# A third score bank and undivided value products in the main loop of a two-layer attention kernel

## The chip, the cores and the metric

The kernel runs on one core of a Trainium2 chip. The metric is the device time of one execution in microseconds (us), lower is better; the number to be predicted is the median of the runs of the changed kernel. Engines are named as the profile names them: PE (TensorE, matmuls; PEld are its weight loads), ACT (ScalarE), DVE (VectorE), POOL (GpSimd) and SP (SyncE, which issues most DMAs here).

## The reference

Two sequences of 1024 tokens with 128 features pass through two blocks, each an attention followed by a small dense layer, all with layer norm in front and a residual added behind:

```python
x = L0_attn_a_x                                            # (2, 1024, 128)
x = x + attn_a(_layernorm(x), Wq, bq, Wk, bk, Wv, bv, Wo, bo)   # 16 heads of 8, 4 key/value heads, rotary, causal
x = x + ffn(_layernorm(x), kernel, bias, a, b)                  # y = x @ int4(kernel) + bias + (x @ a) @ b
x = x + attn_b(_layernorm(x), ...)                              # 16 heads of 8, rotary, causal, own softmax
x = x + ffn(_layernorm(x), kernel, bias, a, b)
# in both attentions:
scores = einsum('bhqd,bhkd->bhqk', q, k) / sqrt(8); scores = where(causal, scores, -inf)
ctx = einsum('bhqk,bhkd->bhqd', softmax(scores), v)
```

## The kernel before, in words

The 32 pairs of sequence and head of a layer are worked on in **groups** of four heads (J = 4): 8 groups in a layer, 16 in all, numbered 0 to 15 here (`N` in the code). Sequence 0 of layer 0 is groups 0 to 3, sequence 1 is groups 4 to 7, and layer 1 is groups 8 to 15. Scores are computed transposed, keys on the partitions and queries along the free axis, so that exp of the scores can go straight into the value product. For exp to be safe, the maximum over the keys has to be known for each query beforehand. So the score matmuls run twice: a first time to take row maxima (queries on the partitions, `max_scores`, L1012), and, one group later, a second time with the maxima folded in as three extra rows of the contraction (L1004).

The main loop (from L978 on PE, and the same double loop on each engine) runs over N = -1 to 16, and for each N over 12 **steps** t: eight key tiles for the second half of the queries (t = 0 to 7), then four for the first half (t = 8 to 11). The widths of the steps are 512 queries for t = 0 to 4 and 8, 384 for 5 and 9, 256 for 6 and 10 and 128 for 7 and 11. In step t of loop N the PE issues, for each head j of the four, one score matmul of group N and one maximum matmul of group N + 1; ACT takes exp of each score bank (L646), DVE reduces each maximum bank (L845 on the diagonal, L850 off it), POOL sets masked probabilities to zero on the diagonal tiles (L539), and two steps later (`PV_LAG`) the PE multiplies the probabilities with the values (`product`, L953). A value product has 32 output rows for each head, so that the four heads stand side by side in the four column quarters of the array, and works in f32; each of its matmuls shows as two in the trace. Before the change a step's product is issued in two halves of half the step's width, after j = 1 and after j = 3.

PSUM has eight banks of 512 f32 columns. Before: three for the maxima (ring `M_RING`), two for the scores (ring `S_RING`: score e waits until exp of e - 2 is done), one that accumulates the value products, one for side work (`X_BANK`) and one for transposes (`T_BANK`).

In every loop there are four transposes at the ends of steps: of the split maxima (`transpose_parts`, L923, t = 1 and 8; DVE copies them out in L753 and SP sends them by four DMAs into the rows of qg that the scores read) and of the finished context (`transpose_ctx`, L931, t = 3 and 10; ACT has copied the accumulator out in L614 at t = 1 and 9, DVE divides by the sums in L762 to L769 a step after the transpose). **Side work** is everything else on a chunk of 512 tokens: transposing the attention output (attn_T), output projection (o), layer-norm transpose (ffn_ln_T, ln_T), dense layer (ffn), and k, q and v of the next layer. The table `SIDE`, filled by `place_side`, says at which step each of these eight starts on the PE; all other engines take their part at fixed distances from it (ACT or DVE empty the bank one step later; SP swaps halves of q or k two steps later and writes the finished parts to DRAM eleven steps later, POOL works 4, 5, 8 and 10 steps later). Side work lies in groups 4 and 5, 8 and 9, 12 and 13, in the lead-in N = -1, and in the tail N = 16.

[...] The DMAs that bring q and k of group N + 2 stand on SP at t = 8 of loop N, in front of the maxima of group N + 1 (t = 9), and wait until the parts of that layer and sequence have been written (`spilled`). That wait is met long before, except for the first group of a sequence of layer 1 (groups 8 and 12, loaded in loops 6 and 10).

## Time and profile before

| what | value |
|---|---|
| median of 3 runs | 631.33 us (628.29 to 631.45) |
| the profiled execution | 629.72 us, span 628.0 us |
| PE busy | 571.4 us, 91% of the span |
| DVE busy | 485.1 us, 77% |
| ACT busy | 396.5 us, 63% |
| POOL busy | 240.5 us, 38% |

The page of the profile divides the span into 40 slices; the PE is busy for nine tenths or nearly all of each slice from about 68 us, where loop 0 begins, to about 580 us, where loop 15 begins. Loop 15 has no maxima to compute, and the tail from 604 us on is a chain of short pieces. Engine busy times overlap, so that they don't add up to the span.

### The profile page before, as it was taken

What the parts mean: (1) busy time and instruction counts of PE and PEld (TensorE: products, weight loads), DVE (VectorE), ACT (ScalarE), POOL (GpSimd) and SP (SyncE); (2) the same over time, 40 slices, a digit from 0 to 9 for tenths busy, and PEclk for the clock granted to TensorE, in tenths of its full rate; (3) what the DMA queues carried; (4) which work ended last, traced back from release to release, by engine and by line L of the source; (5) the groups of instructions that cost most, each with busy time, mean ns of one, the idle gap of its engine ahead of it and who ended that gap; (6) DMA issues with size and microseconds to landing.
All of it is one profiled execution on the core that took longest, in us unless ns stands there. A gap on an engine that the chain in (4) does not pass through costs nothing.

```text
span 628.0 us, 14284 instructions
## 1 busy us (share of the span) xinstructions
PE 571.4 (91%) x5194; PEld 239.8 (38%) x5194; DVE 485.1 (77%) x1657; ACT 396.5 (63%) x909; POOL 240.5 (38%) x419
## 2 busy tenths in 40 slices
PE   3347999999999999999899999999899999999965
PEld 2212333343334444343334344333334353434234
DVE  6978888888888878888788878878688878888023
ACT  1302677676767676877667676777567767676941
POOL 6126952222222363884122353884213250313122
PEclk9758899999999999999999999999899999999995
DMA  6252121101010103022120203121220202100001
GB/s 195 101 161 50 45 86 41 49 2 49 3 49 3 49 2 83 19 69 73 57 77 3 77 2 87 44 70 56 73 77 2 77 21 58 38 3 3 2 1 33
DMA packets 17525, 31.24 MB, mean 50 GB/s; under 512 B 2192, under 2 KB 12976, under 8 KB 15472
## 3 DMA queue, kind: packets, MB, share of 16 engines
q1 hardware_dynamic: 16480, 29.07, 15.6%
q10 hardware_dynamic: 976, 1.27, 0.7%
q8 instruction: 41, 0.67, 0.5%
q14 instruction: 28, 0.23, 0.1%
HBM read 19.45 MB, written 7.34 MB: 43 GB/s over the span
## 4 chain that ended last, share of the span: by engine, by line
PE 74%; ACT 8%; DVE 6%; DMA 4%; POOL 3%; SPq 2%; issue 2%; ACTq 0%; POOLq 0%; DVEq 0%
PE bank L953 24%; PE bank L1004 22%; PE bank L1012 16%; ACT probs L646 4%; PE bank L875 3%; PE bank L931 3%; PE bank L869 2%; PE bank L916 2%; DMA scratch_q<-qk_parts 1%; DMA qg<-top_partsT 1%; ACT xn L573 1%; ACT ctxT L614 1%; DMA kg<-scratch_k 1%; PE bank L923 1%; DVE masked L845 1%
## 5 line engine op out<-in xcount | busy, mean ns | idle before, releaser
L646 ACT ACTIVATE probs<-bank 128x512 f32<-128x512 f32 (+3 forms) x768 | 337.6, 491 | 156.8 <-PE bank L1004 154.4
L845 DVE CUSTOM_DVE_ANT_0 masked<-bank,causal 128x256 bf16<-128x256 f32 (+3 forms) x512 | 228.2, 486 | 68.0 <-PE bank L1012 66.0
L1012 PE MATMUL bank<-kg,qg 125*128 125x512 bf16 (+3 forms) x768 | 246.3, 335 | 22.2 <-DMA kg<-scratch_k 17.9
L1004 PE MATMUL bank<-qg,kg 128*128 128x512 bf16 (+3 forms) x768 | 243.7, 333 | 8.0 <-DMA qg<-top_partsT 4.2
L953 PE MATMUL bank<-probs,vg 128*32 128x256 f32 (+3 forms) x3072 | 204.1, 338 | 3.4 <-ACT ctxT L614 1.1
L850 DVE TENSOR_REDUCE top_lo<-bank 128x1 f32<-128x512 f32 x256 | 163.5, 683 | 28.2 <-PE bank L1012 28.0
L539 POOL TENSOR_SCALAR_AFFINE_SELECT probs<-probs 128x512 f32<-128x512 f32 x128 | 81.8, 639 | 266.4 <-ACT probs L646 266.4
L1004 PEld LDWEIGHTS bank<-qg,kg 128*128 128x128 bf16 x768 | 72.1, 97 | 146.1 <-ACT probs L646 106.4
L953 PEld LDWEIGHTS bank<-probs,vg 128*32 128x32 f32 x3072 | 60.6, 108 | 124.7 <-issue 94.5
L1012 PEld LDWEIGHTS bank<-kg,qg 125*128 125x128 bf16 x768 | 75.8, 99 | 63.7 <-issue 23.1
L845 DVE DVE_READ_ACCUMULATOR2_ANT top<- 128x1 f32 x512 | 41.8, 82 | 0.0
L297 POOL TENSOR_TENSOR rot<-rot,turn 128x512 f32<-128x512 f32 x24 | 30.1, 1274 | 5.3 <-DMA rot<-rot 5.3
L427 POOL TENSOR_SCALAR rstd<-mean_var 128x4 f32<-128x4 f32 x16 | 3.7, 232 | 71.4 <-DVE mean_var L664 71.2
L555 ACT COPY xnT<-bank 128x512 f32<-128x512 f32 x16 | 9.4, 588 | 29.8 <-PE bank L869 29.8
L446 POOL TENSOR_TENSOR x_sb<-x_sb,rows_sb 128x512 f32<-128x512 f32 x16 | 20.3, 1273 | 9.6 <-DMA rot<-rot 7.1
L869 PE MATMUL bank<-ident,xn 128*128 128x128 f32 x64 | 12.5, 328 | 10.7 <-DVE xn L674 10.7
L931 PE MATMUL bank<-ident,ctxT 128*128 128x128 f32 x128 | 21.0, 286 | 0.0
L614 ACT COPY ctxT<-bank 128x512 f32<-128x512 f32 x32 | 19.2, 601 | 1.7 <-PE bank L953 1.7
L875 PE MATMUL bank<-weights,xnT 128*128 128x128 f32 (+1 forms) x128 | 18.3, 290 | 2.1 <-ACT xnT L598 2.1
L762 DVE TENSOR_SCALAR den<-bank 128x16 f32<-128x16 f32 x32 | 5.3, 167 | 18.7 <-PE bank L931 18.7
L916 PE MATMUL bank<-xnT,weights 128*128 128x512 f32 x32 | 18.8, 671 | 1.1 <-DVE v_all L710 0.8
L573 ACT ACTIVATE xn<-x_sb,shift,rstd 128x128 f32<-128x128 f32 x40 | 19.7, 492 | 0.0
(69 smaller groups left out, 353.7 us busy)
## 6 DMA issues: line engine op xcount, KB each, us to landing
qg<-scratch_q SPq DMA_DIRECT2D x48, 192.0 KB
kg<-scratch_k SPq DMA_DIRECT2D x24, 192.0 KB
scratch_k<-qk_parts SPq DMA_DIRECT2D x8, 384.0 KB, 2.6
scratch_q<-qk_parts SPq DMA_DIRECT2D x8, 384.0 KB, 3.0
rot<-rot SPq DMA_DIRECT2D x24, 128.0 KB, 2.3
turn<-in_tables SPq DMA_DIRECT2D x2, 1024.0 KB, 9.4
qg<-top_partsT SPq DMA_DIRECT2D x128, 3.0 KB
x_sb<-in_x SPq DMA_DIRECT2D x4, 256.0 KB, 7.1
```

The lines of the kernel that those rows point to most:

```text
L297: ns.tensor_tensor(rot[:, h, s, a, :], rot[:, h, s, a, :], turn[:, l, a, ts], ALU.mult).then_inc(turned[s], 1)
L539: nc.gpsimd.affine_select(out=p, in_=p, compare_op=ALU.is_ge, fill=0.0, base=0, pattern=[[0, J], [1, P]], channel_multiplier=-1).then_inc( ...
L573: ins = nc.scalar.activation(xn[:, n, :], x_sb[:, n, :], ACT.Identity, scale=rstd[:, site, n:n + 1], bias=shift[:, site, n:n + 1])
L646: nc.scalar.activation(probs[u % P_RING][:, j, 0:width(t)], bank[score_bank(e)[0]][:, 0:width(t)], ACT.Exp, scale=SCALE).then_inc(exp_done, 1)
L845: nc.vector.tensor_tensor_reduce(masked[:, m % M_RING, 0:w], bank[MAX_BANK + m % M_RING][:, 0:w], causal[:, CHUNK - w:CHUNK], 1.0, LOWEST, ...
L850: nc.vector.tensor_reduce(dst[:, T, j:j + 1], bank[MAX_BANK + m % M_RING][:, 0:w], AX.X, ALU.max).then_inc(max_done, 1)
L875: ins = nc.tensor.matmul(bank[b][:, n * t:n * (t + 1)], xnT[:, i, P * t:P * (t + 1)], w, start=True, stop=True)
L916: nc.tensor.matmul(bank[b][:, :], weight(l, kind), xnT[:, i, :], start=True, stop=True).then_inc(proj[s], 1)
L931: ins = nc.tensor.transpose(bank[T_BANK][:, P * t:P * (t + 1)], ctxT[c][:, P * t:P * (t + 1)], ident[:, :])
L953: ins = nc.tensor.matmul(bank[O_BANK][VW * j:VW * (j + 1), q0:q0 + w], vg[G % BUFS][:, kt, jk, :], probs[u % P_RING][:, j, p0:p0 + w], sta ...
L1004: nc.tensor.matmul(bank[sbank][:, 0:w], kg[k][:, jk, P * kt:P * (kt + 1)], qg[k][:, j, q0:q0 + w], start=True, stop=True).then_inc(scores, 1)
L1012: nc.tensor.matmul(bank[MAX_BANK + m % M_RING][:, 0:mw], qg[k1][0:MAX_ROW, j, P * T:P * (T + 1)], kg[k1][0:MAX_ROW, jk, key:key + mw], sta ...
```

## The change

The three score banks use the bank that the transposes had; transposes and side work share one bank, `X_BANK`. A step's value product is one block of four matmuls of the step's full width, after j = 3; in the tail it stands after j = 1. The transposes and the side work move from the end of a step into its middle, after j = 1. Their bank is emptied at the end of the same step (ACT or DVE, after j = 3) instead of during the next. The context is divided a step earlier on DVE. Side work has new steps.

```diff
-S_RING = 2
+S_RING = 3
...
-    place_side(GPB * (_b + 1), 0, 1, _first, (0, 1, 5, 6), (10, 11, 12, 15))
-    place_side(GPB * (_b + 1), 0, 1, _second, (7, 8, 13, 14), (18, 19, 20, 22))
...
+    place_side(GPB * (_b + 1), 0, 1, _first, (0, 2, 6, 7), (12, 14, 16, 17))
+    place_side(GPB * (_b + 1), 0, 1, _second, (4, 5, 9, 11), (18, 19, 21, 23))
...
+PARTS_AT, CTX_AT = (8, 1), (10, 3)
...
-        MAX_BANK, S_BANK, O_BANK, X_BANK, T_BANK = 0, M_RING, 5, 6, 7
-        assert S_RING == 2 and J % S_RING == 0
+        MAX_BANK, S_BANK, O_BANK, X_BANK = 0, M_RING, 6, 7
+        assert S_RING == 3 and PER % S_RING == 0
...
@@ scalar, side @@
-                if j != 1:
-                    return
-                kind, l, i = SIDE.get(u - 1, (None, None, None))
+                kind, l, i = SIDE.get(u, (None, None, None)) if j == J - 1 else (None, None, None)
                 if kind in QK:
                     add_qk_bias(l, i, QK.index(kind), X_BANK)
...
@@ vector, main loop @@
-                    if t == 2 and 0 <= N < GROUPS:
-                        copy_parts(N, 0)
-                    if t == 9 and N + 1 < GROUPS:
-                        copy_parts(N + 1, 1)
...
+                        if j == J - 1 and t == PARTS_AT[1] and 0 <= N < GROUPS:
+                            copy_parts(N, 0)
+                        if j == J - 1 and t == PARTS_AT[0] and N + 1 < GROUPS:
+                            copy_parts(N + 1, 1)
+                        if j == J - 1 and t == CTX_AT[1] and 0 < N < GROUPS:
+                            finish_ctx(N - 1, 0)
+                        if j == J - 1 and t == CTX_AT[0] and 0 <= N < GROUPS:
+                            finish_ctx(N, 1)
...
@@ tensor, product @@
-                w = width(t) // 2
-                q0, p0 = CHUNK - width(t) + half * w, half * w
+                w = width(t)
...
-                    ins = nc.tensor.matmul(bank[O_BANK][VW * j:VW * (j + 1), q0:q0 + w], vg[G % BUFS][:, kt, jk, :],
-                                           probs[u % P_RING][:, j, p0:p0 + w], start=(t == C_STEPS[c][0] and half == 0),
-                                           stop=(t == C_STEPS[c][-1] and half == 1))
-                if half == 1:
-                    ins.then_inc(pv_done, 1)
+                    ins = nc.tensor.matmul(bank[O_BANK][VW * j:VW * (j + 1), CHUNK - w:CHUNK], vg[G % BUFS][:, kt, jk, :],
+                                           probs[u % P_RING][:, j, 0:w], start=(t == C_STEPS[c][0]), stop=(t == C_STEPS[c][-1]))
+                ins.then_inc(pv_done, 1)
...
@@ tensor, main loop @@
-                        if j % 2 == 1 and PV_LAG <= u < GROUPS * NSTEP + PV_LAG:
-                            product(u - PV_LAG, j // 2)
-                    for at, G, cc, transpose in ((1, N, 0, transpose_parts), (3, N - 1, 0, transpose_ctx),
-                                                 (8, N + 1, 1, transpose_parts), (10, N, 1, transpose_ctx)):
-                        if t == at and 0 <= G < GROUPS:
-                            pe.wait_ge(*t_left)
-                            t_left = transpose(G, cc)
-                    if u in SIDE:
-                        b = side_bank(u)
-                        pe.wait_ge(*x_left[b])
-                        x_left[b] = use(*SIDE[u], b)
+                        if j == 1:
+                            if N == GROUPS and u < GROUPS * NSTEP + PV_LAG:
+                                product(u - PV_LAG)
+                            for at, G, cc, transpose in ((PARTS_AT[1], N, 0, transpose_parts), (CTX_AT[1], N - 1, 0, transpose_ctx),
+                                                         (PARTS_AT[0], N + 1, 1, transpose_parts), (CTX_AT[0], N, 1, transpose_ctx)):
+                                if t == at and 0 <= G < GROUPS:
+                                    pe.wait_ge(*x_left[X_BANK])
+                                    x_left[X_BANK] = transpose(G, cc)
+                            if u in SIDE:
+                                b = side_bank(u)
+                                pe.wait_ge(*x_left[b])
+                                x_left[b] = use(*SIDE[u], b)
+                    if PV_LAG <= u < GROUPS * NSTEP:
+                        product(u - PV_LAG)
```

How the PE's own row of instructions changes is seen in step 10 of loop 1, whose scores have 256 columns. L1004 are the scores, L1012 the maxima, L953 the value products of step 8, L931 the transposes of the context. Before:

```order
L1004 MATMUL bank3<-qg1,kg1 128x256
L1012 MATMUL bank1<-kg2,qg2 128x256
L1004 MATMUL bank4<-qg1,kg1 128x256
L1012 MATMUL bank2<-kg2,qg2 128x256
L953 MATMUL bank5<-probs0,vg1 32x256 x4
L1004 MATMUL bank3<-qg1,kg1 128x256
L1012 MATMUL bank0<-kg2,qg2 128x256
L1004 MATMUL bank4<-qg1,kg1 128x256
L1012 MATMUL bank1<-kg2,qg2 128x256
L953 MATMUL bank5<-probs0,vg1 32x256 x4
L931 MATMUL bank7<-ident,ctxT1 128x128 x4
```

In the changed kernel the same step (L1008 scores, L1016 maxima, L960 products, L939 transposes of the context):

```order
L1008 MATMUL bank4<-qg1,kg1 128x256
L1016 MATMUL bank1<-kg2,qg2 128x256
L1008 MATMUL bank5<-qg1,kg1 128x256
L1016 MATMUL bank2<-kg2,qg2 128x256
L939 MATMUL bank7<-ident,ctxT1 128x128 x4
L1008 MATMUL bank3<-qg1,kg1 128x256
L1016 MATMUL bank0<-kg2,qg2 128x256
L1008 MATMUL bank4<-qg1,kg1 128x256
L1016 MATMUL bank1<-kg2,qg2 128x256
L960 MATMUL bank6<-probs0,vg1 32x512 x4
```

The two blocks of value products have become one of double width at the end, and the transposes have moved in front of the second pair of heads.

The new steps of the side work also move POOL's part of it. In loop 6 POOL finishes the parts of k and q of the second chunk (L312, which makes `part2`), between the masks of steps 5, 6 and 7 (AFFINE_SELECT on probs1, probs2 and probs3). Before:

```order
L312 TENSOR_TENSOR qk_parts<-rot,qk_parts 128x512 [waits part1_k]
L539 AFFINE_SELECT probs1<-probs1 128x4x128 [waits exp_done]
L312 TENSOR_TENSOR qk_parts<-rot,qk_parts 128x512 [waits part1_q]
L539 AFFINE_SELECT probs2<-probs2 128x4x128 [waits exp_done]
L539 AFFINE_SELECT probs3<-probs3 128x4x128 [waits exp_done]
```

In the changed kernel (L316 is what was L312, L311 the difference that precedes it, L543 the mask):

```order
L311 TENSOR_TENSOR rot<-rot,qk_parts 128x512 [waits part0_q]
L316 TENSOR_TENSOR qk_parts<-rot,qk_parts 128x512 [waits part1_k]
L543 AFFINE_SELECT probs1<-probs1 128x4x128 [waits exp_done]
L543 AFFINE_SELECT probs2<-probs2 128x4x128 [waits exp_done]
L316 TENSOR_TENSOR qk_parts<-rot,qk_parts 128x512 [waits part1_q]
L543 AFFINE_SELECT probs3<-probs3 128x4x128 [waits exp_done]
```

The last part of q now stands behind the mask of step 6, one step later than before.

## Rows read from the trace of the kernel before

**Rows 1.** The page: busy time by engine, and the granted clock in 40 slices.

```profile
PE 571.4 (91%) x5194; PEld 239.8 (38%) x5194; DVE 485.1 (77%) x1657; ACT 396.5 (63%) x909; POOL 240.5 (38%) x419
PEclk9758899999999999999999999999899999999995
```

**Rows 2.** Busy time by windows: loops 2, 4, 5, 6, 11, 12, 15.

```profile
core 0: us, PE busy (x) PEld busy (x) DVE busy (x) ACT busy (x) POOL busy (x), PEclk, DMA share, GB/s
132.71:163.75 31.04, 30.93 (x308) 12.07 (x305) 26.65 (x92) 21.75 (x50) 6.97 (x18) 1.00 0.09 27
194.79:233.59 38.80, 37.69 (x351) 16.95 (x348) 31.52 (x121) 27.48 (x66) 14.78 (x32) 1.00 0.07 21
233.59:272.46 38.87, 38.06 (x343) 16.80 (x342) 29.28 (x101) 27.76 (x65) 25.05 (x35) 1.00 0.26 68
272.46:305.77 33.31, 31.00 (x308) 12.07 (x305) 27.53 (x96) 23.37 (x54) 18.31 (x32) 1.00 0.20 62
447.77:480.31 32.54, 32.43 (x305) 12.36 (x305) 26.17 (x87) 21.88 (x50) 5.35 (x12) 0.95 0.14 39
480.31:517.42 37.11, 36.51 (x348) 16.85 (x345) 30.35 (x113) 25.88 (x61) 13.36 (x28) 1.00 0.13 41
580.47:603.86 23.39, 21.39 (x236) 7.11 (x233) 1.80 (x9) 20.10 (x46) 5.60 (x12) 1.00 0.01 1
```

**Rows 3.** Timeline of PE in step 4 of loop 2 (start, length, engine, line).

```profile
145.14 0.38 PE L1004 MATMUL bank<-qg,kg 128*128 128x512 bf16 x1
145.36 0.38 PE L1012 MATMUL bank<-kg,qg 125*128 125x512 bf16 x1
145.67 0.64 PE L953 MATMUL bank<-probs,vg 128*32 128x256 f32 x8
146.24 0.39 PE L1004 MATMUL bank<-qg,kg 128*128 128x512 bf16 x1
```

**Rows 4.** Timeline of PE, narrower value products in steps 8 and 9 of loop 2.

```profile
155.27 0.43 PE L953 MATMUL bank<-probs,vg 128*32 128x128 f32 x8
155.62 0.39 PE L1004 MATMUL bank<-qg,kg 128*128 128x512 bf16 x1
...
157.92 0.32 PE L953 MATMUL bank<-probs,vg 128*32 128x64 f32 x8
158.17 0.34 PE L1004 MATMUL bank<-qg,kg 128*128 128x384 bf16 x1
```

**Rows 5.** Timeline of PE and ACT in step 10 of loop 2.

```profile
159.20 0.28 PE L1004 MATMUL bank<-qg,kg 128*128 128x256 bf16 x1
...
160.55 0.28 PE L1004 MATMUL bank<-qg,kg 128*128 128x256 bf16 x1
...
161.67 0.66 PE L931 MATMUL bank<-ident,ctxT 128*128 128x128 f32 x4
...
159.34 0.59 ACT L614 COPY ctxT<-bank 128x512 f32<-128x512 f32 x1
```

**Rows 6.** Timeline of POOL, SP and PE, end of loop 6.

```profile
290.80 1.16 POOL L312 TENSOR_TENSOR qk_parts<-rot,qk_parts 128x512 bf16<-128x512 f32 x1
292.38 0.64 POOL L539 TENSOR_SCALAR_AFFINE_SELECT probs<-probs 128x512 f32<-128x512 f32 x1 [0.42 <-ACT probs L646]
...
291.99 0.37 SPq L354 DMA_DIRECT2D scratch_q<-qk_parts  x1
...
305.77 0.39 PE L1004 MATMUL bank<-qg,kg 128*128 128x512 bf16 x1 [2.20 <-DMA qg<-top_partsT]
```

**Rows 7.** Window and timeline of PE where loop 11 begins.

```profile
446.00:452.00 6.00, 4.23 (x25) 1.29 (x26) 2.53 (x9) 2.24 (x4) 1.45 (x6) 0.72 0.04 12
447.77 0.61 PE L1004 MATMUL bank<-qg,kg 128*128 128x512 bf16 x1 [2.03 <-DMA qg<-top_partsT]
```

**Rows 8.** DVE and ACT by shapes: count, busy us, mean ns of one, idle before.

```profile
L850 DVE TENSOR_REDUCE top_lo<-bank 128x1 f32<-128x512 f32 x256 | 163.5, 683 | 28.2 <-PE bank L1012 28.0
L753 DVE COPY top_partsT<-bank 12x512 bf16<-12x512 bf16 x32 | 12.9, 404 | 4.0 <-PE bank L923 4.0
L646 ACT ACTIVATE probs<-bank 128x512 f32<-128x512 f32 x384 | 209.3, 598 | 84.4 <-PE bank L1004 83.4
```

68 lines of the change are left out of this document (35 added, 33 removed).

## The prediction

> **What bounds the kernel now.** I read the page first, then the windows of single loops, then the timeline of the PE inside a loop, last the lists by shape. On the page the PE is busy for 91% of the span, the next engine, DVE, for 77%, and the clock is granted in full from the third part on [rows 1]. That is an average, so the windows come next: an ordinary loop takes 31.04 us and the PE is busy for 30.93 of them, DVE for 26.65, ACT for 21.75 [rows 2]. Loops 0, 1, 3, 7 and 14 look like loop 2. The loops with side work, 4 and 5 (and their twins 8 and 9) and 12, take 37 to 39 us, and there too the PE has some 1 us of idle time at most. So the PE is the bound from loop 0 to loop 14, with two exceptions. Loop 6 takes 33.31 us with the PE busy for only 31.00; loop 10 is its twin. And in loop 15, without maxima, ACT (20.10 of 23.39) stands next to the PE (21.39) [rows 2].
>
> What the PE spends is seen in one step. A 512-wide score or maximum starts 0.22 us behind the one before (145.14, 145.36), but the value products start 0.31 us behind the last maximum, and the next score 0.57 us behind them [rows 3]. So it costs 0.09 us to come to a block of products. Blocks of 64, 128 and 256 columns hold up the next score by 0.25, 0.35 and 0.57 us [rows 3, 4]: that is a line of 0.32 us / 192 = 1.67 ns per column (128 lies on it, at 0.357) with a fixed part of 0.143 us at zero columns. A block therefore costs 0.233 us whatever its width, and a loop has 24 of them.
>
> **The change, part by part.**
>
> *Products at full width.* Columns stay; 12 of 24 blocks go: 12 x 0.233 = 2.8 us less PE time in a loop. A 512-wide block should hold up the next score by 0.143 + 512 x 1.67 ns = 1.0 us. No row before has 512 columns in the quartered array, so the bounds are 0 (the fixed part grows with width) and 2.8; the three widths lie on a line, so I take 2.8.
> The rows put the fixed part on the block. The Trainium skill, page "TensorEngine Tiling (Array Packing)", section Performance Considerations (Instruction Overhead), puts it on the instruction: some 60 cycles for each matmul. As an estimate from that page, the eight matmuls of a block would be 480 cycles, 0.2 us at 2.4 GHz, and 2.4 us in a loop; the forecast below would be 607. The measured line decides for me.
>
> *Third score bank.* In step 10 the first half takes 1.35 us (159.20 to 160.55) and the second, with the same instructions, 1.12 (160.55 to 161.67): ACT stands at its copy of the context in between, and two score banks are used up [rows 5]. With three, and exps of the third score back, this 0.23 us goes. Elsewhere the PE doesn't wait for exp, so the bank gives nothing more there; the exps of a 512 step, 4 x 0.6 at most [rows 8], fit the 2.9 us that such a step will take.
>
> *Transposes in the middle.* The same instructions, so no PE work changes. What changes is who is late. The transposes of the context in step 10 need ACT's copy, which runs from 0.14 to 0.73 us into the step [rows 5]. At the end of the step it is long done. In the middle the PE arrives after its first two scores and maxima, at 1.12 - 0.57 - 0.09 = 0.46 us, and waits for about 0.3 us, with the scores, maxima and products of the step queued behind it, and ACT and DVE behind those. Bounds 0 and 0.73; I take 0.3. The transposes of step 3 find their copy, made at the end of step 1, ready. Those of the maxima need POOL's splitting, which starts with the loop or at step 8 and is over in little more than a microsecond; the wide first half covers it.
>
> *One bank for side work and transposes; emptied at the step's end.* DVE's copies of the split maxima, 0.404 us each [rows 8], stay where they were among its own instructions, but with less PE time a loop DVE has less room: 26.65 us of work in a loop of under 29. Behind each of the two copies the PE, whose maxima may run only three ahead of DVE, may be stopped. Bounds 0 and 0.81 us; I take 0.4, half of it, since in the steps after (widths 512 after step 1, 256 after step 9) DVE is ahead again. Side uses are moved by a step or two and never fall on one step; they are the same instructions. I cost the moves at nothing: in loops 4, 5, 8, 9, 12 the PE keeps more work than DVE (36.5 after the saving against 31.52 in loop 4 [rows 2]). If that cover goes, a use costs about the copy that it waits for, 0.6 us.
>
> An ordinary loop: -2.8 - 0.23 + 0.3 + 0.4 = -2.33 us, so 28.7.
>
> *Loops 6 and 10* gain nothing. The last piece of the first loads of layer 1 (part2 of q) ends at 290.80 + 1.16 = 291.96, 19.50 us into the loop; SP writes it at 291.99, then loads group 8 and, queued behind that on SP, sends the maxima of group 7; the PE gets both at 305.77, 13.8 us later [rows 6]. In the new order that piece stands behind the mask of step 6. That mask starts 19.92 us into the loop now [rows 6]; with seven shorter steps and an earlier last exp it starts at about 18.0, and 18.0 + 0.64 + 1.16 + 13.8 = 33.6 us. So loop 6 stays at 33.6 against 33.31 now, and the PE idles for some 5 us instead of 2.2. Two loops: +0.6.
>
> *Clock.* Behind a wait of 2.0 us at the start of loop 11 the granted clock averaged 0.72 over 6 us [rows 7], so the PE was at 1.2 GHz for part of it, and loop 11 took 1.5 us more than an ordinary one [rows 2]. Loop 7, behind a wait of 2.2 us, was spared. With 5 us I expect both to pay: +1.5. Bounds 0 and 3.
>
> *Loop 15, lead-in and tail.* In loop 15 PE time falls by 2.8 us, but ACT needs its 20.10 and stands idle for 3.3; I take -0.5 (bounds -2.8 and 0). The lead-in waits for POOL and DVE, its eight side uses keep their steps; the tail is a chain of other work. Nothing for both.
>
> Sum over the 13 loops 0 to 5, 7 to 9 and 11 to 14: 13 x -2.33 = -30.3; +0.6 +1.5 -0.5 makes -28.7. The profiled execution took 629.72 us (span 628.0), so 601. The median of the runs lies 1.6 us above it, and they spread over 3.2: forecast **602 us**.
>
> **Rivals.**
>
> *DVE becomes the bound.* DVE idles for 31.04 - 26.65 = 4.39 us in an ordinary loop, which is where the PE's narrow steps leave it without maxima. The forecast leaves it 2. If the shared bank and the ring of three let it use only half of what is taken (a loop of 29.9), 13 x -1.1 + 1.6 = -13, on the median 618 us. For it: L850 alone waits for the PE in 28.2 of 163.5 us [rows 8], so DVE follows the PE closely. Against it: off the narrow steps a 512-wide maximum takes under 0.69 us, four of them 2.7, less than a 2.9 us step.
> The Trainium skill, "TensorEngine Tiling (Array Packing)", section Performance Considerations (PSUM Bottleneck), says the same as a rule: array packing speeds up TensorE and not the emptying of PSUM, which may come to bound.
>
> *The mid-step bank stops the PE.* Slower than before. In loops 0 to 15 the bank has 64 transposes and 40 side uses, 104 in all. At a use the PE stands in front of its third score, so ACT and DVE run dry, and the bank is freed only behind their last piece of the step before. A use that waits out one emptying costs 0.6 us, as the copy in step 10 [rows 5]: 104 x 0.6 = 62, less 28.7: 664 us. It decides from 0.28 us a use on. For it: in loops 4 and 5 nearly every step uses the bank. Against it: in a full step the last score starts at 6 x 0.22 = 1.3 us, and with its own 0.39 [rows 3], its exp of 0.6 [rows 8] and a copy of 0.6 the bank is free at 2.9, while the next middle comes at 2.86 + 0.89 = 3.75.
>
> *The block's fixed part grows with its width.* Then the saving is not there: 13 x (0.3 + 0.4 - 0.23) + 1.6 = +8: 639 us. Against it: the line through three widths.
>
> **How the numbers follow.** Forecast 0.74, DVE 0.13, stops 0.06, no saving 0.03, and 0.04 that the stalls vanish too. The forecast's own range: without the two waits 13 x -3.03 = -39.4, with +0.6, nothing at the clock and loop 15's -2.8 it is 588 on the profiled execution; with both waits at their upper bounds 13 x -1.49 = -19.4, with +0.6 and +3.0 it is 614, 615 on the median. To take in about half of the DVE case I go to 618. Range 588 to 618. A measurement here tells 0.5%, 3.2 us, from no change. Faster by more: 0.74 + 0.04 + most of the DVE case, 0.89; within 0.5%: 0.04; slower: the two last rivals less a sliver, 0.07.
>
> **What would show it.** An ordinary loop of 28.4 to 29.0 us; a product block of 512 columns that holds the next score for 1.0 us; step 10 with a wait of about 0.3 us in front of L939, and no difference left between its halves otherwise; loops 6 and 10 at 33 to 34 us with the PE idle for about 5 us before loops 7 and 11 and a clock below 1.0 behind it; loops 4, 5, 8, 9 at about 36.5. Wrong would be a longer block (1.1 us and more), waits of the PE's maxima for L847 and L852 in most steps (DVE), or waits in front of the middle uses beyond step 10 (the shared bank).

## The result, and the profile after

The changed kernel takes 622.43 us (median of 4 runs, 620.93 to 624.99), the kernel before 629.81 on the same chip: a ratio of 0.990 with a 95% interval of 0.986 to 0.994. That is 1% faster, where the prediction had 602 us and a range of 588 to 618. About a quarter of the expected gain came. The profiled execution took 620.93 us, with a span of 619.2.

The page of the kernel after, the rows that answer to [rows 1]:

```profile
PE 531.6 (86%) x3610; PEld 219.4 (35%) x3658; DVE 482.8 (78%) x1657; ACT 393.0 (63%) x909; POOL 240.2 (39%) x419
PEclk9759799999999999999899999999999999999995
```

The PE's busy time fell by 40 us, the span by 9. (Some 8 of the 40 are score blocks without a record: 720 of 768 are there, three a loop are missing, and each leaves a gap of 0.16 us in the timeline.) So the work went, as expected, and most of the time stayed: the PE now stands idle where it was busy. The windows of loops 2, 4, 6, 7, 11 and 12 of the kernel after, as in [rows 2], show it loop by loop:

```profile
core 0: us, PE busy (x) PEld busy (x) DVE busy (x) ACT busy (x) POOL busy (x), PEclk, DMA share, GB/s
132.13:162.28 30.15, 28.61 (x205) 10.94 (x208) 26.30 (x89) 21.16 (x50) 6.96 (x19) 1.00 0.10 27
192.44:230.50 38.06, 34.40 (x253) 16.34 (x256) 31.97 (x117) 27.90 (x66) 15.67 (x33) 1.00 0.07 21
268.19:304.23 36.04, 28.91 (x206) 10.65 (x208) 26.48 (x91) 23.55 (x55) 21.25 (x34) 0.99 0.25 78
304.23:335.84 31.61, 30.07 (x205) 11.26 (x208) 26.68 (x89) 21.48 (x50) 5.95 (x13) 0.95 0.13 40
446.14:477.86 31.72, 30.19 (x205) 11.05 (x208) 26.43 (x89) 21.27 (x50) 5.95 (x13) 0.95 0.13 40
477.86:515.19 37.33, 34.37 (x253) 16.34 (x256) 30.83 (x109) 26.61 (x62) 12.88 (x28) 1.00 0.13 41
```

An ordinary loop takes 30.15 us, and for 1.5 us the PE does nothing by the records, about 1.0 without those gaps; before it was 31.04 with 0.11. Loop 4 has 3.7 us of idle PE, loop 6 has 7.1.

Inside a loop I use the step: the time from the start of its first maximum (L1012 before, L1016 after) to that of the next step's. In loop 2 (us):

| kernel | loop | step 0 | 1 | 2 | 3 | 4 | 5 | 6 | 7 | 8 | 9 | 10 | 11 |
|---|---|---|---|---|---|---|---|---|---|---|---|---|---|
| before | 31.04 | 2.66 | 2.66 | 3.09 | 3.57 | 3.04 | 2.61 | 2.19 | 1.76 | 2.81 | 1.99 | 2.89 | 1.76 |
| after | 30.15 | 2.42 | 2.63 | 2.89 | 3.28 | 2.79 | 2.37 | 2.09 | 1.82 | 3.39 | 1.83 | 2.81 | 1.82 |

Steps 0, 3, 4 and 5 each lost 0.24 to 0.29 us, which is the block that went. Step 1 lost almost nothing, step 8 gained 0.58, and steps 7 and 11 are a little longer than before. Three places tell why. First the block of products in step 4, PE's timeline of the kernel after, beside [rows 3]:

```profile
141.82 0.38 PE L1016 MATMUL bank<-kg,qg 125*128 125x512 bf16 x1
142.13 1.07 PE L960 MATMUL bank<-probs,vg 128*32 128x512 f32 x8
143.13 0.39 PE L1008 MATMUL bank<-qg,kg 128*128 128x512 bf16 x1
```

A 512-wide block holds the next score for 1.00 us, the value that the line through the narrower ones gave. Next, step 8 in the timeline of the kernel after, DVE, POOL and PE:

```profile
151.86 0.61 DVE L869 TENSOR_TENSOR top<-top,top_lo 128x16 f32<-128x16 f32 x1
152.54 0.21 POOL L510 CAST top_parts<-top 128x16 bf16<-128x16 f32 x1
...
153.41 0.23 POOL L516 TENSOR_TENSOR top_parts<-rest,top_parts 128x16 bf16<-128x16 f32 x1
...
152.87 0.38 PE L1016 MATMUL bank<-kg,qg 125*128 125x512 bf16 x1
153.78 0.38 PE L931 MATMUL bank<-ident,top_parts 128*12 128x128 bf16 x4 [0.54 <-POOL top_parts L516]
154.10 0.39 PE L1008 MATMUL bank<-qg,kg 128*128 128x512 bf16 x1
```

The transposes of the split maxima, now behind the second head, wait 0.54 us for POOL. POOL could not start before DVE had merged the maxima (L869), and that stands behind DVE's last maximum of step 7. The waits of the whole execution name the same place (engine, line, what was waited for: us in total, times, longest):

```profile
PE bank L931 <- POOL top_parts L516: 14.1, 16, 3.3
PE bank L1016 <- DMA qg<-top_partsT: 8.9, 2, 5.2
```

The 3.3 is in the lead-in, where loop -1 takes 31.22 us against 29.33 (the same wait was 1.6 before). The 8.9 are the ends of loops 6 and 10. Last, step 7 (the fourth head's score, 128 columns wide, stands in the third row):

```profile
150.78 0.22 PE L1008 MATMUL bank<-qg,kg 128*128 128x128 bf16 x1
150.84 0.22 PE L1016 MATMUL bank<-kg,qg 125*128 125x128 bf16 x1
151.20 0.23 PE L1008 MATMUL bank<-qg,kg 128*128 128x128 bf16 x1
```

Elsewhere in this step blocks start 0.06 us apart, here 0.36. The fourth score takes the bank of the first, whose exp has to be over. Before, half a product stood between the second and third head and hid that. ScalarE (ACT) isn't what is full here: it stands idle for 0.88 us before the step's first exp.

```profile
150.87 0.88 ACT L650 ACTIVATE probs<-bank 128x128 f32<-128x128 f32 x4 [0.88 <-PE bank L1008]
```

### The profile page after: what moved, and what is told of

It reads as the page before. It is cut to its first block, busy times and chain, and to the rows that moved or that the text cites. A ratio compares the mean times of both kernels' runs of the same rounds, so it can differ in the third digit from the quotient of the medians.

```text
span 619.2 us, 11132 instructions
## 1 busy us (share of the span) xinstructions
PE 531.6 (86%) x3610; PEld 219.4 (35%) x3658; DVE 482.8 (78%) x1657; ACT 393.0 (63%) x909; POOL 240.2 (39%) x419
## 2 busy tenths in 40 slices
DMA packets 17513, 31.04 MB, mean 50 GB/s; under 512 B 2192, under 2 KB 12976, under 8 KB 15472
## 3 DMA queue, kind: packets, MB, share of 16 engines
q10 hardware_dynamic: 976, 1.27, 0.7%
## 4 chain that ended last, share of the span: by engine, by line
PE 58%; DVE 18%; POOL 7%; ACT 6%; DMA 4%; issue 4%; SPq 2%; ACTq 0%; POOLq 0%
PE bank L960 17%; PE bank L1008 16%; PE bank L1016 14%; DVE masked L847 6%; ACT probs L650 4%; DVE top_lo L852 3%; PE bank L883 3%; PE bank L939 2%; PE bank L924 2%; PE bank L877 2%; DMA qg<-top_partsT 2%; DVE bn L663 2%; PE bank L931 1%; DMA scratch_q<-qk_parts 1%; DMA kg<-scratch_k 1%
## 5 line engine op out<-in xcount | busy, mean ns | idle before, releaser
L650 ACT ACTIVATE probs<-bank 128x512 f32<-128x512 f32 (+3 forms) x768 | 330.4, 495 | 150.8 <-PE bank L1008 129.0
L1016 PE MATMUL bank<-kg,qg 125*128 125x512 bf16 (+3 forms) x768 | 245.0, 334 | 36.1 <-DMA kg<-scratch_k 17.7
L1008 PE MATMUL bank<-qg,kg 128*128 128x512 bf16 (+3 forms) x720 | 221.9, 328 | 4.0 <-ACT probs L650 0.9
L543 POOL TENSOR_SCALAR_AFFINE_SELECT probs<-probs 128x512 f32<-128x512 f32 x128 | 81.7, 638 | 263.4 <-ACT probs L650 263.0
L960 PE MATMUL bank<-probs,vg 128*32 128x512 f32 (+3 forms) x1536 | 163.9, 499 | 0.8 <-issue 0.8
L1008 PEld LDWEIGHTS bank<-qg,kg 128*128 128x128 bf16 x768 | 73.1, 98 | 183.8 <-ACT probs L650 118.4
L1016 PEld LDWEIGHTS bank<-kg,qg 125*128 125x128 bf16 x768 | 75.5, 99 | 74.9 <-issue 21.9
L960 PEld LDWEIGHTS bank<-probs,vg 128*32 128x32 f32 x1536 | 30.4, 108 | 56.0 <-issue 44.4
L559 ACT COPY xnT<-bank 128x512 f32<-128x512 f32 x16 | 9.4, 590 | 28.5 <-PE bank L877 28.5
L939 PE MATMUL bank<-ident,ctxT 128*128 128x128 f32 x128 | 19.9, 278 | 8.3 <-ACT ctxT L618 4.1
L931 PE MATMUL bank<-ident,top_parts 128*12 128x128 bf16 x128 | 12.5, 221 | 14.1 <-POOL top_parts L516 14.1
L585 ACT ACTIVATE rot<-bank,cols_sb 128x512 f32<-128x512 f32 x12 | 8.3, 689 | 18.3 <-PE bank L924 18.3
L939 PEld LDWEIGHTS bank<-ident,ctxT 128*128 128x128 f32 x128 | 14.5, 140 | 15.2 <-issue 6.0
```

The lines of the kernel that those rows point to most:

```text
L543: nc.gpsimd.affine_select(out=p, in_=p, compare_op=ALU.is_ge, fill=0.0, base=0, pattern=[[0, J], [1, P]], channel_multiplier=-1).then_inc( ...
L650: nc.scalar.activation(probs[u % P_RING][:, j, 0:width(t)], bank[score_bank(e)[0]][:, 0:width(t)], ACT.Exp, scale=SCALE).then_inc(exp_done, 1)
L939: ins = nc.tensor.transpose(bank[X_BANK][:, P * t:P * (t + 1)], ctxT[c][:, P * t:P * (t + 1)], ident[:, :])
L960: ins = nc.tensor.matmul(bank[O_BANK][VW * j:VW * (j + 1), CHUNK - w:CHUNK], vg[G % BUFS][:, kt, jk, :], probs[u % P_RING][:, j, 0:w], sta ...
L1008: nc.tensor.matmul(bank[sbank][:, 0:w], kg[k][:, jk, P * kt:P * (kt + 1)], qg[k][:, j, q0:q0 + w], start=True, stop=True).then_inc(scores, 1)
L1016: nc.tensor.matmul(bank[MAX_BANK + m % M_RING][:, 0:mw], qg[k1][0:MAX_ROW, j, P * T:P * (T + 1)], kg[k1][0:MAX_ROW, jk, key:key + mw], sta ...
```

## Experiments

From the profile I held that the lost gain went to PE's own stream, by the transposes of the maxima in the middle and by scores that meet the exps (theory A), with the rival that DVE and its maxima bound the loop (B). All ratios are to the kernel before, run beside each; times are medians.

**The transposes of the maxima back at the step's end.**

```diff
-   (in the middle) (PARTS_AT[1], N, 0, transpose_parts), ... (PARTS_AT[0], N + 1, 1, transpose_parts)
+   (behind product(u - PV_LAG)) the same two, with the same wait for X_BANK
```

> The changed kernel with one part undone: the transposes of the split maxima stand again at the end of steps 1 and 8, right behind the value product, and nothing else is touched. Theory A (the lost gain went to TensorE's own stream: the transposes in the middle wait for POOL in step 8 and change TensorE's shape twice more in steps 1 and 8): step 8 falls from 3.39 to about 2.7 us and step 1 from 2.63 to about 2.45, an ordinary loop from 30.15 to about 29.3, the lead-in by about 1, the whole from 622.4 to about 608. Rival B (VectorE with its maxima sets the step, and a TensorE that is held less only waits for it): the time that leaves the transposes comes back before the maxima, steps 1 and 8 stay within 0.1, 620 to 622. Rival C (the loss lies only in loops 6, 7, 10 and in the lead-in): ordinary loops unchanged, 620.

608.36 us, ratio 0.967 [0.962, 0.971]. Its loop 2, and loops 6 and 7:

```profile
127.57:156.97 29.40, 28.30 (x206) 11.21 (x209) 26.13 (x89) 20.93 (x50) 6.93 (x19) 1.00 0.10 28
...
260.43:294.53 34.10, 28.54 (x206) 10.77 (x209) 26.32 (x91) 23.50 (x55) 21.22 (x34) 0.98 0.25 83
294.53:326.32 31.79, 30.79 (x205) 11.69 (x208) 26.54 (x89) 21.43 (x50) 5.92 (x13) 0.91 0.13 39
```

Step 8 takes 2.57 us and step 1 2.41. Theory A stands: this one placement cost 14 of the 20 us by which the forecast missed. Under B all of it would have come back elsewhere; of the 1.04 us that steps 1 and 8 lost, 0.29 came back in steps 2 and 9, which leaves 0.75 a loop. Not all of the 14 are sure: 2.9 lie ahead of loop 0, and there kernels with the transposes at the step's end differ among themselves by 2.6 us (loop 0's first maximum starts at 67.4 us here and at 70.0 in pe_k_first below, where the wait for POOL is 3.7 us instead of 1.4).

**The same transposes behind the third head.**

```diff
-   for at, G, cc, transpose in ((PARTS_AT[1], N, 0, transpose_parts), ...      # at j == 1
+   if j == 2: the two transpose_parts of steps 1 and 8, with the same wait for X_BANK
```

> The changed kernel, the transposes of the split maxima (steps 1 and 8) one head later: after the third head of the step in place of the second; context transposes and side work stay where the change put them. It tells the wait for POOL from the price of the place itself, TensorE's change to the narrow shape and back. Theory A (the wait for POOL is the larger part): the third head's two blocks and the wait for VectorE's last maximum lie side by side, so of step 8's 3.39 us about 0.5 goes, step 1 stays at 2.63: 29.6 a loop, about 612 to 614. Rival (the place in the middle itself costs most of it, by shape changes and by score blocks that come late to ScalarE): step 8 falls by under 0.2, 618 to 621.

611.41 us, 0.972 [0.970, 0.975]. Loop 2 takes 29.60 us: step 8 is 2.95, step 1 stays at 2.63. Most of the wait for POOL is thus gone, some 0.16 us of it is left in step 8 (the transposes start 0.47 us behind the last maximum, 153.03 to 153.50), and what remains, 0.2 in step 1 and as much in step 8, is the place itself. In step 1 the PE spends 0.31 us from the last maximum to the transposes and 0.32 from them to the next score, in PE's timeline of the kernel after:

```profile
134.99 0.38 PE L1016 MATMUL bank<-kg,qg 125*128 125x512 bf16 x1
135.30 0.39 PE L931 MATMUL bank<-ident,top_parts 128*12 128x128 bf16 x4
135.62 0.39 PE L1008 MATMUL bank<-qg,kg 128*128 128x512 bf16 x1
```

Without them the two blocks would start 0.22 apart, so they cost 0.41 here. Behind a product block they cost 0.2, as the step 1 of 2.41 us shows.

**The merge without the bank, the bank without the merge.** Four kernels: the kernel before with whole products at the step's end or in its middle (two score banks), and the kernel of 608 us with two score banks, or with products in halves.

```diff
 before_whole_end, before_whole_mid:
-   if j % 2 == 1 ...: product(u - PV_LAG, j // 2)
+   if j == 3 (j == 1) ...: product(u - PV_LAG)          # full width
 pe_two_banks:
-S_RING = 3
+S_RING = 2
 pe_halves:
+   product(u - PV_LAG, 0) after the second head, product(u - PV_LAG, 1) after the fourth
```

> The kernel before with one part alone: the two half-width value products of a step become one of full width at the step's end; two score banks, side work and transposes as before. Theory A: the 12 blocks a loop that go save 2.8, and the waits for exp that the half product in the middle used to cover appear, larger than in the changed kernel since there are two score banks (steps 6, 7 and 11 some 0.3 to 0.5 each, others little): 29.3 to 29.8 a loop, 603 to 610. Rival B (VectorE is the bound): little of the 2.8 is seen, 622 to 628. Rival E (the third bank is what carries the change): two banks stop TensorE in every step by about 0.2, 31 a loop, no gain over 630.

> The kernel before with one part alone: the two half-width value products become one of full width after the second head of a step; all else as before. Theory A: the full 2.8 a loop is saved and nothing new waits, since the product stands between the second and third score block as the first half did: about 28.3 an ordinary loop, 586 to 592 in all with the tail. Rival B (VectorE is the bound): 615 to 628. Rival E (third bank needed): exps of the third and fourth head now end the next step's wait, over 605.

> The kernel with the transposes of the maxima at the step's end (608.4), with two score banks in place of three; nothing else is touched, one bank stays empty. Theory A (the merged product puts four score blocks in a row before ScalarE, and only the third bank lets TensorE run ahead of the exps, so that the third bank carries the gain of the merge): as in the kernel before with the merge alone, about 31.5 to 32.5 a loop, 635 to 645. Rival F (as the prediction had it, the third bank is worth 0.23 a loop in step 10): 29.6 a loop, 611 to 613.

> The kernel with the transposes of the maxima at the step's end (608.4), with the value product split again into two halves, after the second head (ahead of the side work) and after the fourth; third score bank, shared bank and side work in the middle stay. So it is the change without the merge. Theory A: the 12 blocks come back (+2.8 a loop), and the waits for exp in steps 6, 7 and 11 go again (some 0.7), the third bank by itself gives under 0.5 a loop: 30.5 to 31.3, 620 to 630. Rival G (the third bank alone was the gain and the merge gives nothing): 29.4 to 29.8 a loop, 608 to 613.

| kernel | us | ratio, interval | loop 2 |
|---|---|---|---|
| before, whole products at the end | 644.56 | 1.023 [1.018, 1.028] | 32.52 |
| before, whole products in the middle | 621.29 | 0.986 [0.982, 0.991] | 31.43 |
| 608 us kernel, two score banks | 628.66 | 0.999 [0.996, 1.001] | 31.88 |
| 608 us kernel, products in halves | 630.40 | 1.001 [0.999, 1.004] | 31.09 |
| 608 us kernel (merge and bank) | 608.36 | 0.967 [0.962, 0.971] | 29.40 |

Theory A was wrong for the first two, which I had at 603 to 610 and 586 to 592. For the last two their loops came as expected (31.5 to 32.5 and 30.5 to 31.3), but the whole with two banks is under the expected 635 to 645, as its loops with side work are short (loop 4: 37.24 us). (The 621 us with whole products in the middle come from its loops with side work, loop 4 in 36.88 us against 38.79; the ordinary loop is longer than before.) The windows of loop 2 with two banks, then with halves:

```profile
131.16:163.03 31.87, 29.67 (x205) 9.92 (x208) 26.61 (x89) 21.95 (x50) 6.93 (x19) 1.00 0.09 26
```

```profile
130.28:161.37 31.09, 30.31 (x300) 12.32 (x304) 26.57 (x89) 21.73 (x50) 6.94 (x18) 1.00 0.09 27
```

With halves the ordinary loop is that of the kernel before (31.09 against 31.04), so the third bank without the merge gives nothing. Not even step 10 got shorter (2.89 in both), and its rows say why. Its first value product begins a new sum in the accumulator that ACT is copying out, and waits for that copy with two score banks and with three (timelines of the weight loads, the kernel before, then halves):

```profile
159.97 0.16 PEld L953 LDWEIGHTS bank<-probs,vg 128*32 128x32 f32 x8 [0.39 <-ACT ctxT L614]
```

```profile
157.30 0.16 PEld L961 LDWEIGHTS bank<-probs,vg 128*32 128x32 f32 x8 [0.44 <-ACT ctxT L618]
```

 Without the bank the merge alone costs: 32.52 against 31.04. Together they give 1.64. So the parts don't add up: the merged product puts four scores in a row, and only the third bank lets them run ahead of their exps. The waits of the PE's weight loads between 130 and 160 us, with two banks first, then with three:

```profile
PEld bank L1008 <- ACT probs L650: 12.3, 24, 0.8
```

```profile
PEld bank L1008 <- ACT probs L650: 7.5, 17, 0.8
```

**The product in the middle.** In place of the end, in the changed kernel and in the kernel of 608 us.

```diff
-   if N == GROUPS and u < GROUPS * NSTEP + PV_LAG:        # at j == 1
+   if PV_LAG <= u < GROUPS * NSTEP + PV_LAG:
        product(u - PV_LAG)
-   if PV_LAG <= u < GROUPS * NSTEP: product(u - PV_LAG)   # at the step's end
```

> The changed kernel with one part changed: the full-width value product of a step stands after its second head, ahead of transposes and side work, in place of the step's end. Theory A, with the second half of the loss put down to score blocks that follow each other four in a row and so meet ScalarE's exp: beside what the transposes cost (0.9 a loop, since the product now stands between them and the maxima and covers POOL) steps 6, 7 and 11 lose the waits for exp (0.14, 0.30 and 0.30) and step 10 most of its wait for the context copy (0.3): an ordinary loop 30.15 to about 28.5, the whole about 595 to 598. Rival B (VectorE is the bound): the same time as the changed kernel, 620 to 622. Rival D (a product in the middle delays the third and fourth score block, so ScalarE starts later and the next product waits for it): steps longer by up to the product's 0.9, over 630.

> The kernel with the transposes of the maxima at the step's end (608.4), with the value product of full width after the second head instead of at the end; context transposes and side work follow it there. The run with the product in the middle of the changed kernel was slower (635.2), against theory A's 595. Theory A2 (the product's place only shifts which four heads stand in a row, so it covers no exp; what it cost there is that transposes and side work then stand in a block with the product, and in step 8 in front of it all the wait for POOL stays): here ordinary steps without transposes (0, 4, 5, 6) stay within 0.1 of 2.42, 2.79, 2.37 and 2.09, and the whole comes to 608 to 615. Rival H (the place in the middle itself costs in every step, as TensorE meets the exps of the wider step before with the next step's first two heads): steps 3, 7, 9 and 11 longer by 0.1 to 0.3 each, 30.3 or more a loop, 620 to 626.

635.22 us, 1.009 [1.006, 1.012], and 620.32 us, 0.986 [0.983, 0.990]. Slower than with the product at the end, both times. The first forecast was plainly wrong: a whole product in the middle does not part the four heads of a step, it makes a row of four from the last two of one step and the first two of the next. In pe_mid (loop 2: 30.03) step 7 stays at 1.81 and step 11 is longer, 1.97, and steps 1, 5 and 8 gain 0.2 each. Two weight loads of maxima in its step 5 wait for DVE, which doesn't happen there with the product at the end (timeline of the weight loads of pe_mid, idle time in brackets):

```profile
143.80 0.10 PEld L1016 LDWEIGHTS bank<-kg,qg 125*128 125x128 bf16 x1 [0.27 <-DVE top_lo L852]
144.40 0.10 PEld L1016 LDWEIGHTS bank<-kg,qg 125*128 125x128 bf16 x1 [0.46 <-DVE top_lo L852]
```

Neither theory had that: theory A2 fails on step 5 and on the sum. H has the sum of 620 to 626, but fails on the loop (30.3 or more) and on steps 3, 7 and 9. Rival D's "over 630" for the first kernel came true; no row here shows its mechanism. That the narrow maxima of a step follow the wide ones of the step before without a product between them, so that DVE is late, I read from these rows; no run tests it.

**Half-width maxima, half-width exps, both**, on the kernel of 608 us. The first leaves out half of the keys of each wide maximum, the second half of all exps, so they price an engine and don't compute the attention. Maxima 128 wide stay whole.

```diff
-   tensor_reduce(..., bank[...][:, 0:w], ...)      activation(probs[...][:, j, 0:width(t)], ...)
+   tensor_reduce(..., bank[...][:, 0:w // 2], ...) activation(probs[...][:, j, 0:width(t) // 2], ...)
```

> The kernel with the transposes of the maxima at the step's end (608.4), and VectorE's maxima read half of their columns (the maxima are then those of half the keys; TensorE computes all blocks as before). VectorE's 2.6 to 3.1 us a step become about 1.6. Theory A (what is left over the forecast is TensorE's stream and ScalarE's exp): ordinary loop stays within 0.3 of 29.4, mostly step 2, 603 to 608. Rival B (VectorE sets the first steps of a loop, where its four maxima last as long as the step): steps 0 to 3 fall by 0.2 to 0.4 each, 28.2 to 28.5 a loop, 590 to 596, unless loops 6 and 10, which end on transfers, give part of it back.

> The kernel with the transposes of the maxima at the step's end (608.4), with every exp over half of its columns (the other half of the probabilities holds older values or zeros; TensorE and VectorE do all they did). In an ordinary loop of that kernel 29.40 us are 1.16 over the 28.24 that the loop before less twelve blocks would be: in steps 2 and 9 some 0.44, which went with the half-width maxima, and in steps 6, 7, 10 and 11 some 0.87. Theory M (the 0.87 is TensorE waiting for exps, as four score blocks in a row run past three banks): 28.4 to 28.7 a loop, steps 6, 7 and 11 at 1.96, 1.53 and 1.53. Rival N (it is TensorE's own, narrow blocks behind a long product): the loop stays within 0.2 of 29.4. The whole 594 to 600 or 606 to 609.

> The same with half-width maxima as well, so that neither ScalarE nor VectorE can hold TensorE by its length; the transfers at the end of loops 6 and 10 stay. Theory M with the DVE part: 28.0 to 28.3 a loop, the prediction's sum for TensorE alone without its two added terms. Rival N: 28.9 to 29.1.

Loop 2 takes 29.00, 29.33 and 28.78 us; the whole 597.63 (0.951 [0.947, 0.954]), and in single runs 600.96 and 586.67. So DVE holds the ordinary loop by 0.40, in steps 2 and 9 (3.03 to 2.85, 1.98 to 1.73), and loops with side work by much more: loop 4 falls from 37.13 to 35.16. Neither theory had this: the ordinary loop lies between A's 29.1 and B's 28.5, nearer to A, and the total between A's 603 and B's 596.

Theory M failed in its size. Half-width exps took 0.07, and steps 7 and 11 stayed at 1.79. That is rival N's number for the loop (within 0.2 of 29.4), but not its mechanism. The fourth score of step 7 still waits, in the timelines of the weight loads and of DVE of that kernel:

```profile
147.16 0.10 PEld L1011 LDWEIGHTS bank<-qg,kg 128*128 128x128 bf16 x1 [0.26 <-ACT probs L653]
147.23 0.10 PEld L1019 LDWEIGHTS bank<-kg,qg 125*128 125x128 bf16 x1
...
146.88 0.29 DVE L850 CUSTOM_DVE_ANT_0 masked<-bank,causal 128x128 bf16<-128x128 f32 x1 [0.56 <-PE bank L1019]
```

With full exps the same wait is 0.31. The single records say why: in the 608 us kernel score 0 of step 7 starts at 145.90, its exp at 146.22 and ends at 146.50, and score 3 starts at 146.56. With half the columns the exp lasts 0.22 instead of 0.28. It is a chain of nearly fixed pieces (0.33 from score to exp, the exp, 0.06 back), not ScalarE's throughput. A second chain ends beside it: the fourth maximum takes the bank of the first, which DVE reads for 0.29 us. Its weights come 0.68 us behind the step's first score in both kernels (145.90 to 146.58, 146.56 to 147.23), so a shorter exp frees the score but hardly the step. No run shortens that chain.

The Trainium skill, page "ScalarE: Activation LUTs", section What ACT_TABLE_LOAD costs, has 186 ns + 0.833 ns a column for an ACTIVATE with immediate scale and bias; as an estimate from that page 293 and 239 ns for 128 and 64 columns, and the measured 0.28 and 0.22 lie 15 to 20 ns below that. That a break in the row hides both chains is seen in pe_halves: its step 7 takes 1.76, less a block's 0.233 that is 1.53, against 1.82 with the merge.

**The end of loops 6 and 10.** In the 608 us kernel loops 6, 7, 10 and 11 take 34.09, 31.79, 35.49 and 31.31 us, 15.1 over four ordinary ones; before, it was 6.0.

```diff
 pe_rest_earlier:
-   (10, rest_of_part1)   ((2, swap), (11, spill))
+   (9, rest_of_part1)    ((2, swap), (10, spill))
 pe_k_first:
-   load(N + 2)                       # q, then k; both wait for all spills
+   load(N + 2, ("k", "q"))           # each waits for the spills of its own kind
```

> The kernel with the transposes of the maxima at the step's end (608.4), with POOL's last subtraction of a q or k projection and its spill one step earlier (nine and ten steps after the projection in place of ten and eleven). Loops 6 and 7, 10 and 11 take 15.1 us over four ordinary loops there, 6.0 in the kernel before. Theory J (the last spill of q starts a chain of transfers of fixed length that TensorE waits for at the end of loops 6 and 10, so a faster loop only waits longer): each chain starts 1.8 to 2.6 us earlier, 603 to 605, other loops unchanged but for loops 4, 5, 8, 9, where POOL's order changes. Rival K (POOL then waits for ScalarE's rounding in the same step and its masks come late): 608 or more.

> The kernel with the transposes of the maxima at the step's end (608.4), with the loads of k ahead of those of q, waiting for the spill of k alone, so that they run while the last spill of q lands (2.5 us from 281.2 to 283.7). Theory J: the loads end about 2 us earlier in loops 6 and 10 and TensorE goes on as much earlier, 603.5 to 605.5. Rival L (the loads and the spill share the DMA engines, so the landing of all six stays where it is, 9.7 us after the spill has landed): 607 to 609.

> The two edits of the chain at the end of loops 6 and 10 together (last subtraction and spill one step earlier, k loaded first), on the kernel with the transposes of the maxima at the step's end (608.4). Theory J: 4 to 4.6 us from each of the two stalls, 599 to 601. If the chain is not what ends these loops: 606 to 609.

607.54 us (0.965 [0.961, 0.969]), 603.93 (0.959 [0.956, 0.963]) and **600.67 (0.954 [0.951, 0.958])**. k first did what theory J said: loops 6 and 10 take 32.87 and 32.69, and from the spill of q to the next loop's first maximum there are 12.1 and 11.9 us instead of 13.4 and 14.8. The earlier subtraction did not: the spill of q goes out 20.71 us into loop 6 (282.63 - 261.92), as without it (281.18 - 260.43 = 20.75). ScalarE's rounding waits for POOL in step 2 of that loop, and the step takes 4.57 us instead of 3.45, which eats the step that was won. In front of the spill POOL then waits for ScalarE's rounding, which is rival K's mechanism, though the whole stayed under K's 608 (timeline of POOL in loop 6 of pe_rest_earlier):

```profile
281.45 1.16 POOL L316 TENSOR_TENSOR qk_parts<-rot,qk_parts 128x512 bf16<-128x512 f32 x1 [0.93 <-ACT qk_parts L570]
```

The 600.67 lies in theory J's 599 to 601, with one of its two edits not working as J had it. Why both together are 3.3 us faster than k first alone stays open; their intervals overlap. The timeline of SP in loop 6 of the kernel with both edits, then the windows of its loops 6 and 7:

```profile
283.37 0.36 SPq L358 DMA_DIRECT2D scratch_q<-qk_parts  x1
283.83 2.14 SPq L339 DMA_DIRECT2D kg<-scratch_k  x3
286.07 2.04 SPq L334 DMA_DIRECT2D qg<-scratch_q  x3
288.15 2.79 SPq L376 DMA_DIRECT2D qg<-top_partsT  x4
```

```profile
262.65:295.08 32.43, 28.69 (x205) 10.76 (x208) 26.60 (x91) 23.50 (x55) 21.19 (x34) 1.00 0.27 87
295.08:324.48 29.40, 28.38 (x205) 11.14 (x208) 26.13 (x89) 20.93 (x50) 6.03 (x14) 1.00 0.14 43
```

The loads are on their way 0.46 us after the spill instead of 2.56, and loop 7 runs at the full clock from its first step. Of the kernels that leave nothing out this is the fastest, 3.5% below the changed one.

## Why the prediction was wrong

The sum for the profiled execution was -28.7 us; -8.8 came (629.72 to 620.93). Against the forecast, loop by loop: loops 0 to 3, 13 and 14 are 7.2 us too long, those with side work (4, 5, 8, 9, 12) 8.0, loops 6, 7, 10 and 11 together 6.3, the time ahead of loop 0 1.5, and loop 15 with the tail 3.1 shorter, which by luck hid that much of the rest. Three steps of the prediction failed: the transposes of the maxima at nothing, the merge and the third bank priced apart, and the side work at nothing.

*Products at full width, -2.8 a loop.* The block's cost was right to the hundredth, in 512 columns too. Counting 0.233 for the block was right, and so was deciding for the row: steps 0, 3, 4 and 5 lost 0.24 to 0.29. The Trainium skill, page "TensorEngine Tiling (Array Packing)", section Instruction Overhead, has some 60 cycles for each matmul; as an estimate from that page a block of eight would be 0.2 us, near the 0.233 of the rows. But the step that takes this as the loop's gain failed. The merge is worth 1.69 (31.09 to 29.40), not 2.8. Of the 1.1 that are missing, 0.4 lie in steps 2 and 9, behind DVE's copies, which the sum has as a term of their own. Some 0.6 lie in steps 6, 7 and 11, where the block in the middle had been hiding something: the way from a score through its exp back to the bank, and beside it that from a maximum through DVE. I compared ScalarE's four exps with the length of a step, which is throughput; what counts is the order, four scores in a row on three banks.

*Third score bank, -0.23.* "Elsewhere the PE doesn't wait for exp" was true of the kernel before and false of the one to be predicted. With the merge the bank is worth 2.48 us a loop (31.88 to 29.40), without it nothing. The 0.23 of step 10 itself was misread: the product there waits for the copy of the accumulator, whatever the number of score banks. I had priced two edits one by one that only work together.

*Transposes in the middle.* For the context in step 10 it was right: L939 waits 0.25 us for the copy, in the timeline of the kernel after, forecast 0.3.

```profile
157.67 0.59 ACT L618 COPY ctxT<-bank 128x512 f32<-128x512 f32 x1
158.40 0.63 PE L939 MATMUL bank<-ident,ctxT 128*128 128x128 f32 x4 [0.25 <-ACT ctxT L618]
```

For the maxima it failed, and this is the largest miss: costed at nothing, they cost 0.75 us an ordinary loop, and with the time ahead of loop 0, of which their part is not settled, 14 us in all. "The wide first half covers it" was not worked out. POOL ends at 153.64, 1.2 us behind the step's first maximum (152.43), and the first half, without a product, is over at about 153.2. The same arithmetic that gave 0.3 for step 10 would have given it. And "the same instructions, so no PE work changes" overlooked that a block's cost depends on its neighbours: 0.2 us in steps 1 and 8 each.

*DVE's copies, +0.4.* In the kernel of 608 us the size was right: half-width maxima take 0.40 off, in the steps behind the copies (that the copies and not the maxima alone make DVE late there is not tested). In the changed kernel it is some 0.1, as steps 2 and 9 lost 0.20 and 0.16 of the block's 0.233; its longer steps 1 and 8 give DVE the time.

*Side work at nothing.* Failed. "The PE keeps more work than DVE" compared busy times of a whole loop (36.5 and 31.5). But in loop 4 the PE stops in the middle of single steps (its timeline of the kernel after):

```profile
206.76 0.63 PE L877 MATMUL bank<-ident,attn 128*128 128x128 f32 x4 [0.81 <-DVE attn L775]
222.86 0.66 PE L877 MATMUL bank<-ident,xn 128*128 128x128 f32 x4 [0.74 <-DVE top_partsT L759]
225.72 0.66 PE L939 MATMUL bank<-ident,ctxT 128*128 128x128 f32 x4 [0.64 <-ACT xnT L559]
```

The first waits for DVE's division of the context. The other two don't read what they wait for: they need the shared bank, which DVE's copy of the maxima and ACT's copy of `xnT` have yet to empty. Such waits for the bank, 0.39 to 0.75 us each, come to 5.7 us in the loops with side work, which are 8.0 too long (of each wait of L939, the 0.25 for the context's copy is in the forecast); no run gives the transposes a bank of their own again. The prediction named the price, 0.6 us a use, and put it at nothing. Half-width maxima shorten loop 4 by 2 us, and its two waits for DVE (0.81 and, in the kernel of 608 us, 1.27) are gone with them. The rule of the Trainium skill, page "TensorEngine Tiling (Array Packing)", section PSUM Bottleneck, that array packing speeds up TensorE and not the emptying of PSUM, is seen in these loops (2 us) more than in the ordinary one (0.40). The transposes of the maxima have their part in loop 4 too: it takes 38.06, and 37.13 with them at the step's end, against the forecast's 36.5.

*Loops 6 and 10, +0.6; clock, +1.5.* The mechanism was right and the size was off. Loop 6 took 36.04 and loop 10 34.53 against 33.6. The spill of q went out 20.7 us behind the loop's first maximum (288.93 - 268.19), not 19.8 into the loop. The mask in front of the last piece had to wait for the exps of its own step, and the seven steps before had become 0.83 us shorter (19.82 to 18.99), not the 1.9 of the forecast (timeline of POOL of the kernel after):

```profile
287.14 0.64 POOL L543 TENSOR_SCALAR_AFFINE_SELECT probs<-probs 128x512 f32<-128x512 f32 x1 [0.48 <-ACT probs L650]
```

From the spill to the next loop's first maximum it took 15.3 us in loop 6 and 13.8 in loop 10, in the kernel of 608 us 13.4 and 14.8. The chain's length is thus not fixed at the forecast's 13.8; why it varies stays open. The clock's term held: a wait of 5.19 us in front of loop 7, the granted clock 0.75 in the 6 us behind it, part of them at 1.2 GHz, and 1.5 us over an ordinary loop, as in loop 11 (timeline of PE where loop 7 begins, then the window behind it):

```profile
304.23 0.63 PE L1016 MATMUL bank<-kg,qg 125*128 125x512 bf16 x1 [5.19 <-DMA qg<-top_partsT]
```

```profile
304.23:310.23 6.00, 6.00 (x31) 1.97 (x34) 4.49 (x11) 4.10 (x8) 0.00 (x0) 0.75 0.00 0
```

*Loop 15 and the tail, -0.5.* They gained 3.6 us (47.3 to 43.7), more than the whole bound of 2.8. ScalarE's 20 us stood beside the PE's 21; that they don't bound the loop I read from the gain, no run tests it.

Of the rivals, DVE as the bound gave a time near the measured one (618) by a mechanism that the ordinary loop shows in two steps only (and L850's 28.2 us of waiting, named for it, stand beside its 163.5 busy us, not within them); the mid-step stop of the PE was right in kind, by the bank itself in the loops with side work and by late operands with 0.54 us in step 8 and 0.25 in step 10, and wrong in number, as it is not found at all 104 uses.

## What to carry to other kernels

Before a block is removed or moved, list what it hides: who works while it runs, and at what time each operand of the work behind it is ready; a wait that is absent from the trace of before is not thereby absent from the kernel after. Price edits of one resource and of the order that uses it together, since here the merge alone cost 1.5 us a loop, the bank without it gave nothing, and both gave 1.6. Where a chain of transfers ends a stretch, shortening the work in front only lengthens the wait; start the transfers that don't depend on the last piece ahead of it.

## What was not expected of the hardware

An exp over 64 columns took 0.22 us and one over 128 took 0.28, so the chain from a score through its exp to the next score of the same bank fell only from 0.66 us to 0.60. And four narrow transposes (12 output rows) cost the PE 0.41 us between two score blocks and 0.2 behind a product block, the same instructions in both places.
